# A recommendation tower on one core: the sixth field group picked by one-hot matmuls in every chunk

## The diff under test

Group 5 (fields 4, 5, 7 and 8, with tables of 1,250 rows) is picked in all four chunks, where before it was gathered in chunks 1 to 3. Gathered groups go from 27 to 24, indirect DMAs from 432 to 384, pick blocks from 106 to 136. The picks that chunk 0's pairs make for chunk 1 go on from pair 38 to pair 48. In chunks 1 and 2 the four groups' 34 blocks stand at pairs 6 to 9, 11 to 14 and 28 to 49, the last ten of them two to a pair from pair 44. The split of the fourth table into its parts moves from pairs 3 and 5 to pairs 2 and 4 of chunk 0, and the MLP's steps from layer 1 on move one pair earlier.

```diff
@@ -23,13 +23,13 @@
 
 
 
-KINDS = ["PPGPGPGGGG"] + ["PPGPGGGGGG"] * (CHUNKS - 1)
+KINDS = ["PPGPGPGGGG"] * CHUNKS
 PICK_S = [s for s in range(GROUPS) if KINDS[0][s] == "P"]
-GATHER_S = [s for s in range(GROUPS) if KINDS[1][s] == "G"]
+GATHER_S = [s for s in range(GROUPS) if KINDS[0][s] == "G"]
 PICK_P = 128
 GG = len(GATHER_S)
-GATHERED = (38, 39, 9, 10, 13, 15, 16, 18, 4, 5, 7, 8, 25, 26, 31, 0, 11, 20, 21, 23, 29, 1, 6, 14, 22, 27, 28, 30)
-PICKED = ((2, 3, 12, 17), (19, 24, 32, 33), (34, 35, 36, 37), GATHERED[8:12])
+GATHERED = (38, 39, 9, 10, 13, 15, 16, 18, 25, 26, 31, 0, 11, 20, 21, 23, 29, 1, 6, 14, 22, 27, 28, 30)
+PICKED = ((2, 3, 12, 17), (19, 24, 32, 33), (34, 35, 36, 37), (4, 5, 7, 8))
 FIELD_AT = [f for s in range(GROUPS) for f in
             (PICKED[PICK_S.index(s)] if s in PICK_S else GATHERED[SLOTS * GATHER_S.index(s):SLOTS * GATHER_S.index(s) + SLOTS])]
 
@@ -82,13 +82,14 @@
         COLS_AT[_c - 1][NP - 3] = (_c, _s)
     else:
         COLS_AT[_c][0] = (_c, _s)
-PICK_AT = [{13 + n + n // 12: [(n // 8, n % 8)] for n in range(24)},
-           {p: [(g, v)] for g, at in enumerate((6, 30, 40)) for v, p in enumerate([*range(at, at + 4), *range(at + 5, at + 9)])}]
+PICK_AT = [{13 + n + n // 12: [(min(n // 8, 3), n - 8 * min(n // 8, 3))] for n in range(34)}, {}]
+for _n, _p in enumerate([*range(6, 10), *range(11, 15), *range(28, 44), 44, 44, 45, 45, 46, 46, 47, 47, 48, 49]):
+    PICK_AT[1].setdefault(_p, []).append((min(_n // 8, 3), _n - 8 * min(_n // 8, 3)))
 
 OWN_PICKS = {1: [(2, 0), (2, 1), (2, 2)], 2: [(2, 3), (2, 4), (2, 5)], 3: [(2, 6), (2, 7)],
              6: [(3, 0), (3, 1)], 7: [(3, 2), (3, 3)], 8: [(3, 4), (3, 5)], 9: [(3, 6)], 10: [(3, 7), (3, 8)], 11: [(3, 9)]}
 
-SPLIT_AT = (3, 5)
+SPLIT_AT = (2, 4)
 DW_EARLY = 4 * 8
 
 
@@ -101,7 +102,7 @@
 MLP_KINDS = [("cent", 0), ("var", 0)] + [("layer1", m) for m in range(M1)] + [("layer2", m) for m in range(M2)] \
     + [("layer3", 0)]
 MLP_STEPS = len(MLP_KINDS)
-MLP_PLACES = ((3,), (4,), (16,), (17,), (18,), (19,), (20, 21, 22, 23), (24, 25, 26, 27), (28,))
+MLP_PLACES = ((3,), (4,), (15,), (16,), (17,), (18,), (19, 20, 21, 22), (23, 24, 25, 26), (27,))
 MLP_NEEDS = {"var": 0, "layer2": 1 + M1, "layer3": MLP_STEPS - 2}
 LN_OPS = 2
 LN_AT = {6: 0, 7: 1}
```

## The computation

```python
e = stack([tbl_f[ids[:, f]] for f in range(40)], axis=1)   # 2048 x 40 x 32
xi, xj = e[:, idx_i, :], e[:, idx_j, :]                    # all 780 pairs of fields
t = einsum('bpe,pef->bpf', xi, W)                          # a 32x32 matrix for each pair
p = einsum('bpf,bpf->bp', t, xj)
h = p @ dense_w + dense_b                                  # 780 -> 16
z = (h - mu) * rsqrt(var + 1e-3) * gamma + beta
h = concatenate([z, dense_ctx], axis=1)                    # 32
h = relu(h @ W_top1 + b_top1)                              # 512
h = relu(h @ W_top2 + b_top2)                              # 256
y = h @ W_top3                                             # 1
```

## The kernel as it stood

| | before |
|---|---|
| median of 3 runs | 613.65 us (613.35 to 614.76) |
| the profiled execution | 612.85 us, its span 610.4 us |
| mean granted TensorE clock | 0.986 |
| PE busy | 583.8 us (96%), 4,720 matmul records |
| DVE busy | 541.0 us (89%) |
| ACT busy | 206.0 us (34%) |
| POOL busy | 421.4 us (69%), 432 indirect DMAs, mean 973 ns |
| DVE one-hot (L533) | 65 of them, mean 763 ns |
| ACT one-hot (L366 and L369) | 41 of them, mean 1,994 and 1,911 ns |
| DVE transpose of a gathered group (L500) | 27 of them, median 702 ns; DVE idle before them 5.4 us in all |
| chain that ended last | POOL 61%, issue 19%, PE 17% |

### Its profile

One profiled execution on the slowest core, in us unless ns is written; L12 is line 12 of the kernel. 1 busy time (PEld: TensorE's weight loads), 2 busy tenths in 40 slices (PEclk: granted clock), 3 DMA queues, 4 the chain that ended last, 5 costly groups with the idle time before them and its releaser, 6 DMA issues.

```text
span 610.4 us, 11197 instructions
## 1 busy us (share of the span) xinstructions
PE 583.8 (96%) x4720; PEld 172.0 (28%) x4720; DVE 541.0 (89%) x532; ACT 206.0 (34%) x170; POOL 421.4 (69%) x437
## 2 busy tenths in 40 slices
PE   2898999999999999999999999999999989999977
PEld 1332232232322222233223222223222222222223
DVE  5998999999999987899999987899999976799961
ACT  3463667490017410375505510183700100000011
POOL 6778777777777777777777777777777777773000
PEclk9998999999999999999999999999999989999997
DMA  8594110111111211111111210110111111100000
GB/s 231 150 286 126 48 48 13 49 15 48 15 16 14 48 15 14 14 31 31 48 16 14 48 15 14 15 15 13 15 16 14 13 14 15 13 14 8 1 0 1
DMA packets 20113, 23.45 MB, mean 38 GB/s; under 512 B 9040, under 2 KB 16928, under 8 KB 19808
## 3 DMA queue, kind: packets, MB, share of 16 engines
q0 software_dynamic: 13856, 7.16, 8.7%
q1 hardware_dynamic: 6080, 15.48, 8.2%
q10 hardware_dynamic: 128, 0.11, 0.1%
HBM read 22.76 MB, written 0.06 MB: 37 GB/s over the span
## 4 chain that ended last, share of the span: by engine, by line
POOL 61%; issue 19%; PE 17%; DMA 1%; DVE 1%; ACT 0%; SPq 0%; DVEq 0%
POOL x_rows L278 61%; PE t_ps L637 6%; PE h_ps L652 6%; PE t_ps L751 1%; PE side_ps L686 1%; PE t_ps L642 1%; PE side_ps L683 1%; DMA x_rows<-in_table,index 0%; PE t_ps L742 0%; DMA base<-in_base_rows 0%; DVE u L494 0%; ACT z_last L396 0%; DVE ln_rstd L506 0%; DVE hid L597 0%; ACT h_sums L378 0%
## 5 line engine op out<-in xcount | busy, mean ns | idle before, releaser
L278 POOL DMA_INDIRECT x_rows<-in_table,index x432 | 420.5, 973 | 132.9 <-issue 131.3
L494 DVE TENSOR_TENSOR u<-t_ps,x_cols 128x1024 f32<-128x1024 f32 x400 | 464.5, 1214 | 39.3 <-PE t_ps L637 36.7
L637 PE MATMUL t_ps<-x_cols,w_sb 32*128 32x512 f32 x1440 | 231.3, 641 | 1.0 <-ACT x_cols L347 0.9
L652 PE MATMUL h_ps<-u,dw 128*16 128x512 f32 x1600 | 213.8, 599 | 0.0
L637 PEld LDWEIGHTS t_ps<-x_cols,w_sb 32*128 32x128 f32 x1440 | 74.0, 183 | 162.5 <-issue 89.0
L622 PE MATMUL side_ps<-hot,parts 128*32 128x512 bf16 x1272 | 87.8, 396 | 15.1 <-DVE hot L533 11.6
L366 ACT ACTIVATE hot<-wide,iota_sb 128x2048 bf16<-128x2048 f16 x41 | 81.7, 1994 | 21.5 <-PE side_ps L622 19.5
L369 ACT ACTIVATE hot<-hot 128x2048 bf16<-128x2048 bf16 x41 | 78.3, 1911 | 1.3
L652 PEld LDWEIGHTS h_ps<-u,dw 128*16 128x16 f32 x1600 | 37.1, 96 | 102.7 <-issue 66.0
L622 PEld LDWEIGHTS side_ps<-hot,parts 128*32 128x32 bf16 x1272 | 27.9, 98 | 95.6 <-issue 57.4
L533 DVE TENSOR_SCALAR hot<-wide,iota_sb 128x2048 bf16<-128x2048 f16 x65 | 48.6, 763 | 0.5 <-PE side_ps L622 0.4
(11 more groups left out here) (47 smaller groups left out, 72.5 us busy)
## 6 DMA issues: line engine op xcount, KB each, us to landing
x_rows<-in_table,index POOLq DMA_INDIRECT x432, 2.4
wide<-wide_scratch SPq DMA_DIRECT2D x13, 512.0 KB, 4.0
x_rows<-in_pick_tables SPq DMA_DIRECT2D x3, 512.0 KB, 5.8
dw<-in_dense_w SPq DMA_DIRECT2D x4, 336.0 KB
w_sb<-in_w_pairs SPq DMA_DIRECT2D x1, 1216.0 KB, 19.3
w_sb<-in_w_pairs SPq DMA_DIRECT2D x1, 960.0 KB, 16.7
w_sb<-in_w_pairs SPq DMA_DIRECT2D x1, 704.0 KB
x_rows<-in_pick_tables SPq DMA_DIRECT2D x1, 640.0 KB, 4.6
```

The costliest lines, as they stand in the source:

```text
L278: pool.indirect_dma_start(x_rows[:, ring_of(c, s), n, :], None, table, bass.IndirectOffsetOnAxis(ap=index[:, j, c, n:n + 1], axis=0),).the ...
L494: nc.vector.tensor_tensor(u[:, n % U_RING], t_ps[:, n % T_RING], x_cols[:, g:g + 1, :].to_broadcast([128, 2, CB]), ALU.mult).then_inc(u_ok, 1)
L637: last = nc.tensor.matmul(t_ps[:, n % T_RING, i, :], w_sb[rows, at:at + ROW], x_cols[rows, x_of(c, a), :], start=True, stop=True)
L652: last = nc.tensor.matmul(h_ps[32 * r:32 * r + DENSE, :], dw[:, 4 * p + r, :], u[:, n % U_RING, i, :], start=p == 0, stop=p == NP - 1)
```

## Forecast, written ahead of the run

The prediction took TensorE and VectorE as almost level, TensorE slower with the picks, the gather hardly mattering. 613.65 + 24.8 (blocks) - 4.6 (slack) - 5 (late gather) = 628.9, put at 628 us as more may hide; range 617 to 636.

## On the chip

Run time went up by 1.4%.

| | before | after |
|---|---|---|
| median of 4 runs | 613.86 us (613.35 to 614.76) | 621.10 us (620.98 to 621.66) |
| ratio to before | | 1.0136, 95% interval 1.0103 to 1.0170 |
| profiled execution, its span | 612.85, 610.4 us | 620.98, 619.1 us |
| mean granted TensorE clock | 0.986 | 0.992 |
| pick blocks | 106 | 136 |

The change made the kernel slower by 1.4%. From the page of the changed kernel: the busy times of part 1, the chain of part 4, and the groups of part 5 that changed most.

What follows compares the result with a forecast made beforehand.

Steps and rivals of the forecast that it cites:

- What bounds the kernel: TensorE and VectorE almost level, the gather hardly: Around the change, a pair without a pick takes TensorE 2.05 us and VectorE 2.26; the gather hardly sets the pace.
- 30 blocks at 0.83 us each, 24.8 us, less 4.6 us of slack: 20.2 us: On TensorE, 30 added pick blocks cost 24.8 us; 22 pairs that had no block hide 0.21 us each, 4.6 us.
- VectorE's added one-hots fit, as TensorE is the slower engine: VectorE gains 15 one-hots of 0.76 us and loses three transposes of 0.70 us, which fits beside the slower TensorE.
- The blocks that double up on a pair hide nothing, and cost TensorE's time: On pairs 44 to 48, doubled blocks hide nothing, each costing TensorE the 0.83 us of a block.
- The block work as a whole: All 30 added pick blocks together: 24.8 us on TensorE less 4.6 us hidden, 20.2 us.
- About 5 us back from the late gather in chunk 3: In chunk 3, without the late gather's 1.85 us wait and 3 us of low clock, about 5 us come back.
- The earlier split of the fourth table: zero: Moving the fourth table's split earlier was put at zero gain.
- The strongest way to the other side: TensorE's modelled busy time hides waits that swallow all 30 blocks, leaving the 5 us gain: 608.5 us; faster 0.10.

## Afterwards

### Why the prediction was right, and where its sum was off

The main cause of the slowdown is the work of the 30 added pick blocks in pairs that had no room for it: by the starts of the pairs in the two traces, from pair 38 of chunk 0 to the start of chunk 3 the changed kernel loses 17.1 us against before. Against it stand 6.0 us in chunk 3, where a gather that landed late in the old kernel is gone, and 1.6 us near the beginning. With the picks of one chunk alone added to the old kernel (ten blocks in place of 30), the late gather was gone just the same and the kernel took 0.9976 of the time before (0.9955 to 0.9996), where the whole change takes 1.0136 (1.0103 to 1.0170). So the picks for chunks 2 and 3 cost what the total lost, and they replaced gathers that were no longer late.

The prediction was 628 us, slower with a chance of 0.87, in a range of 617 to 636; 621.1 us were measured. The direction and the mechanism were right, and the loss of 7.2 us is half of what the sum said. Step by step:

- *What bounds the kernel: TensorE and VectorE almost level, the gather hardly.* Right. The 61% that GpSimd had in the chain of waits before was worth one late gather in chunk 3, and in the profiled execution a smaller one in chunk 2 that the prediction didn't see. Taking 60 us of gather work off GpSimd gave 6.0 us and, in that execution, 0.8 us more.
- *30 blocks at 0.83 us each, 24.8 us, less 4.6 us of slack: 20.2 us.* Mis-sized; the pairs show 17.1. The 0.83 us is the length of a block's record. Consecutive blocks of 12 matmuls move on by 0.65 us: a record of 12 is 0.83 us, one of 24 is 1.48, one of 36 is 2.13. At 0.65 the 30 blocks are 19.5 us. The Trainium skill ("TensorEngine Tiling (Array Packing)", Tiling Modes) lists four tiles for matmuls 128 rows high and 32 columns wide, and says that different tiles can work in parallel. With the 215.7 ns from start to start that the Trainium skill gives for 512 columns at the full clock ("TensorE: Matmul & The Clock Gate", Part 1), 12 matmuls in three rounds of four would be an estimated 0.65 us; the trace agrees, with 0.65 us.
- *VectorE's added one-hots fit, as TensorE is the slower engine.* In pairs with one block this held, with next to nothing to spare: TensorE needs 2.68 us, and VectorE 2.27 us plus half a one-hot of 0.76, 2.65 us. How close the two are shows when TensorE's part is cut: with two thirds of the new matmuls left out, ten such pairs fell only from 27.94 to 26.18 us (23.15 before the change), and with the one-hots cut to a quarter too, to 24.54. In pairs with two blocks it failed.
- *The blocks that double up on a pair hide nothing, and cost TensorE's time.* Such pairs are 44 to 47 of chunks 1 and 2 (the prediction said 44 to 48), and this step failed: three of the four took 3.88 us where TensorE needs 3.33. VectorE makes one-hots three pairs ahead, which is six blocks ahead when pairs are doubled, and the ring of one-hot tiles holds four. So it stands still 0.87 us in each pair until a pick matmul frees a tile, with the multiplies behind it in its program. With six tiles in the ring these pairs fell to 3.34 us, 3.2 us in all by the trace. ScalarE, whose one-hots take 3.83 us each, looked like the cause and was not: with two thirds of the new matmuls left out and ScalarE's work unchanged these pairs took 3.45 us, and with fewer one-hots on ScalarE and more on VectorE the kernel got slower, 624.3 us.
- *The block work as a whole.* That 20.2 us came within 3.1 of the measured 17.1 is in part luck. The blocks were priced 5.3 us too high, the stalls of the doubled pairs, 3.2 us, were left out. Put right, the sum is 19.5 - 4.6 + 3.2 = 18.1 us, and the measured 17.1 hold the 0.8 us won by the gather in chunk 2.
- *About 5 us back from the late gather in chunk 3: 1.85 us of waiting and 3 us of low clock.* Right. The old kernel with that gather shortened took 0.9930 of the time before, and the two pairs behind the gather gave 5.4 us. The other 0.6 us of chunk 3 did not come with the shortened gather; beside the gather chunk 3 differs only in the MLP's steps, which stand one pair earlier and were not run alone.
- *The earlier split of the fourth table: zero.* Too low. The changed kernel is 1.6 us ahead after it. In the trace of the old kernel TensorE waits 2.80 us for that split, in the changed one it waits 1.30 us for a multiply there; all three kernels with the late split show the one wait and all five with the early split the other (1.30 to 1.42 us). The split alone was not run.

Together, the block work was put 3.1 us too high, the gain of chunk 3 some 1 us too low, and what the beginning and the end gain, 2.3 us, was left out. The remaining 1.5 us lie between the profiled executions and the rest: the two spans differ by 8.7 us, the medians by 7.2. The strongest way to the other side, that the blocks vanish in time that TensorE only seems busy, was wrong: of the 19.5 us that they need, 13.9 were paid even without the stalls of the doubled pairs.

### What to carry to other kernels

Before work is moved off an engine that leads the chain of waits, look for the wait that it really ends: here 60 us of gathers ended in one wait that counted, and one gather in three removed it. The price of an inserted group of packed matmuls is the distance to the next instruction's start, not the length of its record, and it has to be set against every engine that the insertion loads. When more blocks are put into a step, count how many buffers the lead then asks for: a producer that runs ahead by steps and not by buffers stalls in its own program order, and all that stands behind it.

### What the runs showed of the hardware that was not expected

A wait of 1.85 us of TensorE cost 5.4 us. Right behind it the granted clock fell to 0.50, the lower of the two levels (1.2 in place of 2.4 GHz), and stayed there for the 6 us of this window of the kernel before:

```profile
499.00:505.00 6.00, 6.00 (x18) 1.24 (x20) 3.02 (x3) 0.69 (x1) 4.48 (x6) 0.50 0.10 14
```

The eight records of a pair's sums took 1.91 us there in place of 1.05. In the three kernels where the gather came in time (the changed one, the old one with the gather shortened, and the old one with the picks of one chunk added) the granted clock was 1.00 at this place and the sums took 1.05 us. The Trainium skill ("TensorE: Matmul & The Clock Gate", Part 1) says that the gate knows these two levels only; the 0.50 and the ratio of 1.8 in the records agree.
